# Cross-attention and FP4 feed-forward: first scores around the sums of the unit in front, one-instruction head sums on VectorE, context split on GpSimd

**Profiler page.** The page is one execution under the profiler, slowest core; times in us unless marked ns, Lnnn a source line. Parts: engine busy times, 40 slices in busy tenths (PEclk is TensorE's granted clock), DMA queues, the critical chain, the costliest instruction groups (busy, mean ns, idle before and its releaser), DMA issues. The chain is left out here.

```text
span 1131.5 us, 21124 instructions
## 1 busy us (share of the span) xinstructions
PE 1045.3 (92%) x7004; PEld 874.3 (77%) x7004; DVE 799.3 (71%) x1215; ACT 515.9 (46%) x964; POOL 550.6 (49%) x452
## 2 busy tenths in 40 slices
PE   5977999999999999999999998387999999999996
PEld 5876888778778787787787866276888888888885
DVE  6946688677787886877878865588666666666643
ACT  3432554654645546546455445544333333333321
POOL 4010765864756658647566567244333333333311
PEclk9988999999999999999999997599999999999998
DMA  8666265364453652634536336610212122111000
GB/s 275 194 181 148 74 180 150 81 168 112 128 159 101 175 152 76 170 112 126 162 100 175 100 96 208 218 56 29 66 57 68 64 65 73 56 56 56 28 19 28
DMA packets 93213, 128.48 MB, mean 114 GB/s; under 512 B 13680, under 2 KB 52976, under 8 KB 93168
## 3 DMA queue, kind: packets, MB, share of 16 engines
q1 hardware_dynamic: 93168, 127.90, 39.2%
HBM read 63.53 MB, written 27.23 MB: 80 GB/s over the span
## 5 line engine op out<-in xcount | busy, mean ns | idle before, releaser
L920 DVE TENSOR_REDUCE mx<-max_banks 112x1 f32<-112x752 f32 x256 | 231.3, 933 | 77.4 <-PE max_banks L1027 77.0
L858 ACT ACTIVATE probs<-score_bank 125x448 f32<-125x448 f32 x384 | 202.9, 541 | 95.9 <-PE score_bank L1048 92.2
L1027 PE MATMUL max_banks<-kstack,qstack 96*112 96x376 f32 x512 | 137.5, 360 | 20.4 <-DVE mx L920 10.8
L1048 PE MATMUL score_bank<-qstack,kstack 98*125 98x224 f32 x768 | 152.3, 287 | 3.0 <-DMA qstack<-mrow 1.4
L1048 PEld LDWEIGHTS score_bank<-qstack,kstack 98*125 98x125 f32 x768 | 131.9, 191 | 22.5 <-ACT probs L858 7.0
L95 PE MATMUL gu_banks<-w_hi,yT_hi 128*128 128x512 f32 (+1 forms) x336 | 126.2, 376 | 2.5 <-DVE raw_buf L1525 2.5
L97 PE MATMUL gu_banks<-w_hi,yT_lo 128*128 128x512 f32 (+1 forms) x336 | 124.7, 371 | 0.0
L769 POOL TENSOR_TENSOR half_sum<-probs 125x448 f32<-125x448 f32 x72 | 83.7, 1162 | 77.3 <-ACT probs L858 77.3
L1027 PEld LDWEIGHTS max_banks<-kstack,qstack 96*112 96x112 f32 x512 | 77.8, 180 | 51.9 <-DVE mx L920 24.4
L147 POOL TENSOR_TENSOR code_h<-raw_buf,ninv_h 128x1408 f32<-128x1408 f32 x14 | 37.8, 2698 | 127.2 <-DVE ninv_h L139 127.2
L95 PE MATMUL side_bank<-ctx_hi,early_w 128*128 128x376 f32 (+1 forms) x256 | 88.4, 345 | 6.9 <-POOL ctx_lo L754 6.8
(11 more groups left out here) (135 smaller groups left out, 2396.7 us busy)
## 6 DMA issues: line engine op xcount, KB each, us to landing
kstack<-kT_hi SPq DMA_DIRECT2D x256, 93.8 KB, 2.2
raw_buf<-ctxT SPq DMA_DIRECT2D x8, 1500.0 KB, 7.0
kstack<-kT_lo SPq DMA_DIRECT2D x128, 93.8 KB, 2.2
qstack<-q_s SPq DMA_DIRECT2D x96, 112.0 KB, 2.3
w_s<-w_T SPq DMA_DIRECT2D x33, 256.0 KB, 2.2
wt<-w_items SPq DMA_DIRECT2D x8, 1024.0 KB, 5.6
early_w<-w_s SPq DMA_DIRECT2D x4, 1024.0 KB, 7.8
late_lo<-w_s SPq DMA_DIRECT2D x5, 768.0 KB, 7.2
```

Of the source, the lines that this page charges most:

```text
L858: nc.scalar.activation(probs[:, h, 2 * cp * SQ:2 * (cp + 1) * SQ], score_banks[(HALF * h + cp) % 2][0:CH, 0:2 * SQ], ACT.Exp, scale=SCORE_ ...
L920: nc.vector.reduce_max(mx[:, 2 * h + t:2 * h + t + 1], max_banks[0:QT, t, :, 0:KH], AX.XY).then_inc(max_ready, 1)
L1027: last = nc.tensor.matmul(max_banks[0:QT, t, s, 0:KH], qstack[0:96, g, h, t * QT:(t + 1) * QT], kstack[0:96, g, h, k0:k0 + KH], start=True ...
L1048: last = nc.tensor.matmul(score_banks[(HALF * h + cp) % 2][0:CH, k * SQ:(k + 1) * SQ], kstack[0:STACK, g, h, c * CH:(c + 1) * CH], qstack[ ...
```

**Starting point.**

| what | before |
|---|---|
| time, median of 3 runs | 1131.69 us |
| the profiled execution: its own time, its span | 1133.28 us, 1131.5 us |
| PE busy | 1045.3 us, 92% |
| PEld busy | 874.3 us, 77% |
| DVE busy | 799.3 us, 71% |
| ACT busy | 515.9 us, 46% |
| POOL busy | 550.6 us, 49% |
| mean granted TensorE clock, share of full speed | 0.973 |

**Computes.**

```python
# x (8, 224, 512), context (8, 750, 512), 16 heads of 32, feed-forward width 1408; all float32
def attention(q, k, v):
    qh, kh, vh = proj(q, wq, bq), proj(k, wk, bk), proj(v, wv, bv)
    scores = einsum('bhqd,bhkd->bhqk', qh, kh) / sqrt(32)
    probs = softmax(scores, axis=-1)
    ctx = einsum('bhqk,bhkd->bhqd', probs, vh)
    return ctx.transpose(0, 2, 1, 3).reshape(B, S, 512) @ wo.T + bo

x = x + attention(layernorm(x), context, context)
# fp4_linear: inputs and weights are put on a grid of FP4 values, scaled in blocks of 16
h = layernorm(x)
x = x + fp4_linear(silu(fp4_linear(h, w_gate)) * fp4_linear(h, w_up), w_down)
```

**Patch.** The diff does these things:

- The low parts of the key and value weights are made by GpSimd, not VectorE, in `prepare`; the first context is split at the end of `prepare` too, and the waits for the last stores of `prepare` move into `attend`. The key stack is in two halves, of which the second belongs to `attend`.
- From the second context on, GpSimd makes all four low chunks.
- The first pair of scores of the next unit goes out between the products and the sums of a unit, the second pair behind the sums. ScalarE takes the first exponential ahead of copying out the products.
- VectorE adds the six chunks of a head in one reduction, and in g = 1 it takes two heads and GpSimd two. One early maximum comes ahead of the last head's sum and two behind it.
- In g = 0 the steps of the weights' quantisation move a little behind.

```diff
+            def weights_lo(n):
+                k, c = divmod(n, KC)
+                pool.wait_ge(w_hi_ready, n + 1)
+                nc.gpsimd.tensor_tensor((wk_lo, wv_lo)[k][:, c, :], wraw_kv[:, k, c],
+                                        (wk_hi, wv_hi)[k][:, c, :].bitcast(F32), ALU.subtract)
+
+            for n in range(KC + 2):
+                weights_lo(n)
             quant.ratios(pool, 0, 0, wt[:, :], 512)
+            for n in range(KC + 2, 2 * KC):
+                weights_lo(n)
             quant.values(pool, 0, 0, wt[:, :], 512)
+            for c in (0, 2):
+                pool.wait_ge(ctx_hi_ready, c + 1)
+                nc.gpsimd.tensor_tensor(ctx_lo[:, c, :], ctx_raw[:, c, :], ctx_hi[:, c, :].bitcast(F32),
+                                        ALU.subtract).then_inc(ctx_lo_ready, 1)
...
+                if b == B - 2:
+                    act.wait_ge(first_ctx_loaded, 16)
+                    for c in range(KC):
+                        nc.scalar.activation(ctx_hi[:, c, :], ctx_raw[:, c, :], ACT.Copy
+                                             ).then_inc(ctx_hi_ready, 1)
...
-                if b < 4:
-                    weights_lo(b)
...
+            for c in (1, 3):
+                dve.wait_ge(ctx_hi_ready, c + 1)
+                nc.vector.tensor_tensor(ctx_lo[:, c, :], ctx_raw[:, c, :], ctx_hi[:, c, :].bitcast(F32),
+                                        ALU.subtract).then_inc(ctx_lo_dve, 2)
...
+EARLY_SCORES = 2
...
-            if c < 2 - h % 2:
+            if h == 0 and c >= EARLY_SCORES or 0 < h < HG - 1 and c < 2:
                 main += maxima[:1]
                 maxima = maxima[1:]
-            main.append(("scores", h, c))
+            if h > 0 or c >= EARLY_SCORES:
+                main.append(("scores", h, c))
...
-        POOL_HEADS, DVE_HEADS = (HG, 3, 3, 3), (0, 1, 1, 1)
+        POOL_HEADS, DVE_HEADS = (HG, 2, 3, 3), (0, 2, 1, 1)
...
             load_items(0)
+            sp.wait_ge(q_stored[0], 32 * (B // 2))
+            sp.wait_ge(q_stored[1], 32 * (B // 2 - 1) + 32 * G)
...
-                for c in (0, 2) if isinstance(b, int) and b == 0 else range(KC - 1):
+                for c in range(KC):
...
-            split_ctx(0)
+            pool.wait_ge(q_stored[0], 32 * (B // 2))
+            pool.wait_ge(q_stored[1], 32 * (B // 2 - 1) + 32 * G)
+            pool.wait_ge(item_stored, 16)
+            for g in range(G // 2):
+                for h in range(HG):
+                    wait(pool, ones_ready, g * HG + h)
+                    pool.memset(late_kstack[96:STACK, g, h, :].bitcast(F32), 1.0).then_inc(ones_ready, 1)
+            pool.wait_ge(ones_ready, G // 2 * HG)
...
+                    def exponentials(h, cp):
+                        if cp == 0:
+
+                            bb, gg = (b, g - 1) if g > 0 else (b - 1, G - 1)
+                            if h < POOL_HEADS[gg]:
+                                wait(act, sums_ready, sums_count(bb, gg, h))
+                            else:
+                                wait(act, dve_sums_ready, dve_sums_count(bb, gg, h))
+                        act.wait_ge(scores_done, b * (G * PAIRS) + (PAIRS * g + HALF * h + cp + 1))
+                        nc.scalar.activation(probs[:, h, 2 * cp * SQ:2 * (cp + 1) * SQ],
+                                             score_banks[(HALF * h + cp) % 2][0:CH, 0:2 * SQ],
+                                             ACT.Exp, scale=SCORE_SCALE).then_inc(probs_ready, 1)
+                        if g == 0 and (h, cp) in ((0, 2), (1, 1), (2, 1), (3, 0)):
+                            quant.magnitudes(act, b * W_BATCH + h, wt[:, h, :], 512)
+
+                    exponentials(0, 0)
                     if g > 0:
                         take_products(b * G + (g - 1), g - 1, b, products_bank(g - 1, last))
                     elif not isinstance(b, int) or b > 0:
                         take_products(b * G - 1, G - 1, b - 1, products_bank(G - 1, False))
+                    for cp in range(1, EARLY_SCORES):
+                        exponentials(0, cp)
...
-            def split_ctx_end(b):
-
-                c = KC - 1
-                dve.wait_ge(ctx_hi_ready, b * KC + (c + 1))
-                nc.vector.tensor_tensor(ctx_lo[:, c, :], ctx_raw[:, c, :],
-                                        ctx_hi[:, c, :].bitcast(F32), ALU.subtract
-                                        ).then_inc(ctx_lo_dve, 2)
...
-            def head_sums(b, g, h, part):
-
-                n = 2 * (b * sum(DVE_HEADS) + (sum(DVE_HEADS[:g + 1]) - HG + h))
-                two = half_sum[:, h, 0:2 * SQ]
-                if part == 0:
-                    dve.wait_ge(pv_done, b * G + g)
-                    dve.wait_ge(probs_ready, b * (G * PAIRS) + (PAIRS * g + HALF * h + 2))
-                    nc.vector.tensor_tensor(two, probs[:, h, 0:2 * SQ], probs[:, h, 2 * SQ:4 * SQ], ALU.add
-                                            ).then_inc(dve_added, 1)
-                else:
-                    dve.wait_ge(probs_ready, b * (G * PAIRS) + (PAIRS * g + HALF * h + HALF))
-                    dve.wait_ge(dve_added, n + 1)
-                    nc.vector.tensor_tensor(two, two, probs[:, h, 4 * SQ:6 * SQ], ALU.add
-                                            ).then_inc(dve_added, 1)
-                    dve.wait_ge(dve_added, n + 2)
-                    nc.vector.tensor_tensor(half_sum[:, h, 0:SQ], half_sum[:, h, 0:SQ],
-                                            half_sum[:, h, SQ:2 * SQ], ALU.add).then_inc(dve_sums_ready, 1)
+            def head_sums(b, g, h):
+
+                dve.wait_ge(pv_done, b * G + g)
+                dve.wait_ge(probs_ready, b * (G * PAIRS) + (PAIRS * g + HALF * h + HALF))
+                nc.vector.reduce_sum(half_sum[:, h, 0:SQ], probs[:, h, :].rearrange("p (c q) -> p q c", q=SQ),
+                                     AX.X).then_inc(dve_sums_ready, 1)
...
-                        elif op == "scores" and g > 0 and at == [HG - 1, 1]:
-                            head_sums(b, g, HG - 1, 0)
-                        elif op == "scores" and g == 0 and at[1] == 1:
-                            h = at[0]
+                        elif op == "head" and POOL_HEADS[g] <= at[0] < HG - 1:
+                            head_sums(b, g, at[0])
+                        elif op == "scores" and g == 0 and at in ([1, 0], [1, 2], [2, 2], [3, 1]):
...
+                    if has_early(g, last):
+                        early_maxima(b * G + (g + 2), range(1))
                     if g > 0:
-                        head_sums(b, g, HG - 1, 1)
+                        head_sums(b, g, HG - 1)
                     if has_early(g, last):
-                        early_maxima(b * G + (g + 2), range(EARLY))
-                    if g == 0 and not last:
-                        split_ctx_end(b + 1)
...
+            def first_scores(b, g, cp):
+
+                if cp == 0:
+                    pe.wait_ge(m_stacked[g], b * (16 * M_DMAS) + 16 * M_DMAS)
+                if isinstance(b, int) and b == 0 and g == 2 and cp == 0:
+                    pe.wait_ge(ones_ready, G // 2 * HG)
+                scores(b, g, 0, cp)
+
             def context_ready(b, c):
-                if isinstance(b, int) and b == 0:
-                    if c % 2:
-                        pe.wait_ge(ctx_lo_dve, c + 1)
-                    else:
-                        pe.wait_ge(ctx_lo_ready, c // 2 + 1)
-                elif c < KC - 1:
+                if not isinstance(b, int) or b > 0:
                     pe.wait_ge(ctx_lo_ready, ctx_lo_count(b, c))
-                else:
-                    pe.wait_ge(ctx_lo_dve, b * 2 + 4)
 
...
+            for cp in range(EARLY_SCORES):
+                first_scores(0, 0, cp)
...
-                            if h == 0 and cp == 0:
-                                pe.wait_ge(m_stacked[g], b * (16 * M_DMAS) + 16 * M_DMAS)
...
+                    carry, ng = divmod(g + 1, G)
+                    if not (last and g == G - 1):
+                        first_scores(b + carry, ng, 0)
                     pe.wait_ge(sums_ready, sums_count(b, g, POOL_HEADS[g] - 1))
                     if g > 0:
...
                     last_mm.then_inc(pv_done, 1)
+                    if not (last and g == G - 1):
+                        first_scores(b + carry, ng, 1)
```

More of the change, by code:

```diff
@@ L182, in make_identity, with prepare @@
                        base=0, pattern=[[-1, P]], channel_multiplier=1).then_inc(ready, 1)
-def prepare(nc, x, wqT, bq, wkT, wvT, w_items, wk_hi, wk_lo, wv_hi, wv_lo, q_s, w_s, kstack, qstack,
-            ctxT, ctx_raw):
+def prepare(nc, x, wqT, bq, wkT, wvT, w_items, wk_hi, wk_lo, wv_hi, wv_lo, q_s, w_s, early_kstack,
+            ctxT, ctx_raw, ctx_hi, ctx_lo, ctx_hi_ready, ctx_lo_ready, ctx_lo_dve, q_stored, item_stored):
     with ExitStack() as ctx:
@@ L199, in prepare @@
         X_SLOTS = 3
-        wraw = sb("wraw", [P, 3, KC, D])
```

(89 more changed lines are left out.)

20 lines of the change are left out of this document (3 added, 17 removed).

**Outcome.** New time over old: 1.0169, so slower.

The changed kernel takes 1151.01 us (median of 4 runs, 1148.35 to 1155.96) against 1132.45 us measured beside it: 1.0169 times as long, with a 95% interval of 1.0132 to 1.0206. The profiled execution took 1151.76 us with a span of 1150.0 us.

A forecast was written before the change was run, and what follows sets the result against it. The prediction took TensorE to set the pace in the attention stage, busy for 193.60 of 200 us. It summed 1131.7 - 5 (start) - 1 (stage before) - 4 (units) to about 1122 us, range 1112 to 1131 us.

The forecast's parts named there:

- The start: Attention stage start: first context split a stage earlier wins 5 us; eight fewer VectorE subtractions before it win 1 us.
- Three adds of a head become one reduction: Units, VectorE: one reduction of 1344 elements, estimated at 1.6 us, replaces three adds (first 1.11 us, last 0.76 us).
- VectorE has about 1 us less to do per head: Units: the single reduction saves VectorE about 1 us per head, and the first early maximum comes ahead of it.
- Two pairs of scores fill TensorE's waits at the ends of units: Unit ends: two score pairs fill TensorE's waits; some pairs wait for shift rows, so 4 of 20 us won.
- The strongest way to slower: 31 units: scores wait for shift rows, GpSimd late with four chunks; 0.5 us each, about 1141 us; slower 0.13.

**Why the prediction was wrong.**

The prediction forecast 1122 us; 1151.01 us was measured, slower by 1.69%. The main cause is the sum on VectorE: one reduction of a head takes 2.50 us, in a unit with g = 1 two of them stand behind each other with a maximum between them, and TensorE waits 2.1 us for them at the end of nearly every such unit (18.8 us for sums from 140 to 690 us, 2.6 us before). In four of seven batches TensorE's granted clock then is below full in part of the next unit (0.84 to 0.92 over the unit), another 0.9 to 2.4 us each time. So the units, counted at 4 us won, lost 23 us. With the sums of the kernel before put back, and a 1 MB load issued behind the shift rows and not ahead of them, the kernel takes 1127.9 us.

- **The start, 5 + 1 us expected from splitting the first context a stage earlier and from less work for VectorE there: right.** TensorE's first projection starts at 70.00 us instead of 76.42, and the first unit ends 5.5 us earlier. With all of the units put back and only the new start and the contexts on GpSimd left, the kernel took 1128.0 us, 0.9956 times the time of the kernel before.
- **Three adds of a head become one reduction, at an estimated 1.6 us from the 933 ns that a maximum of 752 elements takes: this step failed.** The estimate took the price of a row that reads its elements as they lie. This sum reads each element 896 bytes behind the one before. Read as they lie (which gives other sums than the softmax needs), the same 1344 elements in the same groups of six took 1.54 us; strided they took 2.50 us. Nor is one instruction cheaper than three: the three adds, put in the same late place, took 1.75 us, while the 2.8 us that they took before were mostly beside work of GpSimd. The Trainium skill, "SBUF — State Buffer", section "Door 1: The DMA port swizzle", says that accesses within one 16-byte line run at full bandwidth and each step to a new line pays a penalty. The two runs agree with it in direction, with 62% more time; that the lines are the reason is not shown.
- **VectorE has about 1 us less to do per head: wrong in size (2.50 us against 2.8) and in what it counts.** What counts is the time from a head's last exponential to its sum, not VectorE's load. Before, the first add ran ahead of the last exponential; now the whole sum comes behind it and behind a maximum, and in g = 1 twice. With one head on VectorE there again, g = 1 took 15.04 instead of 16.7 us, the 2.50 us reduction still in place.
- **Two pairs of scores fill TensorE's waits at the ends of units, 4 us expected: the waits went, the time did not come.** TensorE's wait for maxima fell from 8.0 to 0.5 us between 140 and 690 us; with sums, scores and quantisation steps of before it was 5.2 us, and with the sums of before and the load moved 1.2 us. But the pair is over in 0.47 us, which does not cover the late sums. And the scores wait for the shift rows, as the prediction said they might, behind something it did not look at: in g = 2 a 1 MB load is issued just ahead of the rows in the same DMA queue. In the kernel before, where the scores came later, that cost little (1.4 us of waiting). With the sums of before and the load moved, the seven full batches took 528.0 us against 529.8, so 1.8 of the 4 us, in one execution each; the last batch took 4.1 us more, at a granted clock down to 0.57 in one unit.
- **The two waits hide each other.** With the sums put back alone the kernel still took 1142.1 us: the wait for sums fell to 2.0 us and that for the rows rose from 1.3 to 12.8 us. With the load behind the rows alone it took 1152.0 us, no gain. With both it took 1127.9 us. So of 23 us lost to the two together, putting the sums back gave back 9, and moving the load another 14 only after that. With the sums late, the rows are in time: the load is issued 2.7 us ahead of them, not 1.7 us, and TensorE comes to the scores later. That the DMA queue catches up during the stop in g = 1 is argued from its timeline, not tested by itself.
- **The strongest way to slower**, scores that wait for the rows and a GpSimd that four context chunks make late, 0.5 us in each of 31 units and 1141 us in all, had losses at the ends of units right, but neither the engine nor the units: in the changed kernel the rows cost 1.3 us of waiting between 140 and 690 us, GpSimd is done early (in g = 1 it idles 7.95 us ahead of 306.79 us, in g = 2 5.06 us ahead of 324.23 us), and its context chunks took 1.79 us, not 2.07. The change keeps GpSimd early by taking a head from it in g = 1; with the units of before and four chunks, TensorE waited 8.5 us for it.

What the early scores by themselves are worth is open: with sums as before and the load moved the kernel takes 1127.9 us with them and, with the load where it was, 1128.0 us without them. The chunks' place on GpSimd and the start were not run apart.

**What to carry to other kernels.**

Price a reduction by a row with the same stride, not only by its count of elements, and price it at its place: from the last input to the consumer, on a queue with everything in front of it. When a consumer is moved earlier, ask which of its other inputs the old place was hiding, and what stands ahead of it in that queue. If repairing the measured cause gives back less than its wait, look for the next wait that has moved in before judging the theory; and when one part is put back, put back the places of the steps tied to it, or the run measures those.

**What the hardware showed unexpectedly.**

Single stops of 1.4 to 2.1 us in a TensorE that is otherwise busy came ahead of a fall of its clock from 2.4 to 1.2 GHz (a granted clock of 0.50 from 305.50 to 310.00 us in the changed kernel). Units behind such stops had a granted clock of 0.84 to 0.92, with matmuls of 376 columns at 0.52 to 0.54 us at first instead of 0.34 us, while behind other stops of the same length the clock stayed at 1.00 (2.07 us of idle time in the unit from 606.12 us on, and 1.00 in the next). One late transfer can then cost twice: 1.5 us of waiting and about 1.35 us in the next unit (15.05 against 13.7 us with the sums put back).

Single executions of the kernel with three late adds spread from 1132.8 to 1143.7 us, and go with their mean granted clock: 0.977 and 0.973 in the two shortest, 0.966 to 0.971 in the others. With the sums of before and the load moved, where nearly all such stops are gone, they spread from 1126.5 to 1129.6 us. That the stops make the spread is argued: with one head on VectorE in g = 1 there are such stops too, and four executions lay within 2.5 us.

Two transfers of 3.5 KB issued behind a 1 MB load were in 4.5 us after their issue, 6.1 us after that of the load, in the unit read; with the load behind them, 3.0 us were enough.

VectorE's add of 448 elements took 0.63 us in the mean where GpSimd was mostly idle beside it (three late adds), and 1.11 us in the kernel before, where GpSimd adds at the same time: three adds there cost more than the one strided sum (2.8 against 2.50 us), and without GpSimd beside them less (1.75 us).
